# A language tower's quantized gated layer: two of six products on GpSimd, three maxima a batch, and earlier loads and scales

## The edit

- Of the six products of a batch, those of blocks 1 and 3 go another way: ScalarE evicts the up bank with its scale into `work` (`ACT.Copy`), and GpSimd multiplies that by the Silu in place. Blocks 0, 2, 4 and 5 stay with VectorE. The waits that counted six products now count two kinds.
- The absolute maxima of a batch are taken by three reductions, over block 0, blocks 1 and 2, and blocks 3 to 5, in place of six.
- ScalarE runs a Silu of one column ahead of its wait for the scales, which places the table load there.
- ScalarE's scaling of the input waits for the reciprocal alone, not for the two products behind it; the reciprocal for the down projection is made ahead of the output's scale row.

```diff
--- before.py
+++ after.py
@@ -287,6 +287,8 @@
         pq = [carve("x", [PW], BF16) for _ in range(2)]
         o_sb = [carve("x", [BK, D], F32) for _ in range(2)]
 
+        POOLED = (1, 3)
+        OURS = (0, 2, 4, 5)
         PIECES = 4
         PIECE = PW // PIECES
         SIN_STEPS = 2 * 6
@@ -305,6 +307,17 @@
 
         def rows(ap, n=NT):
             return ap.unsqueeze(1).to_broadcast([P, n, D])
+
+        def product_done(eng, s, i):
+
+            if i in POOLED:
+                after(eng, "prod_pool", 2 * s + POOLED.index(i) + 1)
+            else:
+                after(eng, "prod", 4 * s + OURS.index(i) + 1)
+
+        def three_before(s, i):
+
+            return (s, i - 3) if i >= 3 else (s - 1, i + 3)
 
         def gated_banks(i):
 
@@ -657,7 +670,12 @@
                         if i == 0:
                             after(pe, "xqT", s + 1)
                         gate, up = gated_banks(i)
-                        after(pe, "prod", IC * s + i - 2)
+                        before, j = three_before(s, i)
+                        if j in POOLED:
+                            after(pe, "up_out", 2 * before + POOLED.index(j) + 1)
+                            after(pe, "silu", IC * before + j + 1)
+                        else:
+                            after(pe, "prod", 4 * before + OURS.index(j) + 1)
                         for dst, wT in ((gate, wgT), (up, wuT)):
                             for half in range(2 if i == IF else 1):
                                 o = dst[0:P, 0:BT] if i < IF else dst[half * IR:(half + 1) * IR, 0:BT // 2]
@@ -868,7 +886,8 @@
             act.wait_ge(sem("swd_mm"), 1)
             A(swd_r[:, :], bank1[3][:, 0:D], ACT.Copy).then_inc(sem("act_weights"), 1)
 
-            act.wait_ge(sem("scale_ready"), 1)
+            A(qs[:, 12:13], cols[:, 4:5], ACT.Silu)
+            act.wait_ge(sem("input_scale"), 1)
 
             def scale_input(s):
 
@@ -888,9 +907,13 @@
                     if live(s, NB):
                         n = BT if i < IF else BT // 2
                         after(act, "gated_mm", IC * s + i + 1)
-                        after(act, "prod", IC * s + i + 1 - SILUS)
+                        act.wait_ge(sem("scale_ready"), 1)
+                        product_done(act, *three_before(s, i))
                         A(silu[:, i % SILUS, 0:n], gated_banks(i)[0][:, 0:n], ACT.Silu, scale=gscale[:, 0, i:i + 1]
                           ).then_inc(sem("silu"), 1)
+                        if i in POOLED:
+                            A(work[:, ds(s * PW + i * BT, BT)], gated_banks(i)[1], ACT.Copy, scale=gscale[:, 1, i:i + 1]
+                              ).then_inc(sem("up_out"), 1)
                 if live(t + 1, NB):
                     scale_input(t + 1)
 
@@ -1283,14 +1306,15 @@
             named(link_reduce, "amax_all")
             dve.wait_ge(sem("gmax"), 1)
             link(TT(qs[:, 2:3], qs[:, 1:2], small[:, SIG:SIG + 1], ALU.mult))
-            link(dve.reciprocal(qs[:, 4:5], qs[:, 2:3]))
+            named(dve.reciprocal(qs[:, 4:5], qs[:, 2:3]), "input_scale")
             link(TS(gscale[:, 0, :], swg[:, :], qs[:, 2:3], None, ALU.mult))
             named(TS(gscale[:, 1, :], swu[:, :], qs[:, 2:3], None, ALU.mult), "scale_ready")
 
-            def largest(s, i):
-
-                after(dve, "prod", IC * s + i + 1)
-                dve.tensor_reduce(pmax[:, ds(s * IC + i, 1)], work[:, ds(s * PW + i * BT, BT if i < IF else BT // 2)],
+            def largest(s, n, lo, hi):
+
+                for i in range(lo, hi):
+                    product_done(dve, s, i)
+                dve.tensor_reduce(pmax[:, ds(s * 3 + n, 1)], work[:, ds(s * PW + lo * BT, min(hi * BT, PW) - lo * BT)],
                                   AX.X, ALU.max, apply_absolute_value=True).then_inc(sem("pmax"), 1)
 
             def gated_dve(t, u):
@@ -1305,26 +1329,28 @@
                         after(dve, "xq_whole", t)
                         after(dve, "xqT_mm", t)
                         TS(xqb, x3s, QMAX, -QMAX - 1.0, ALU.min, ALU.max).then_inc(sem("xq"), 1)
-                    if live(s, NB):
+                    if live(s, NB) and i in OURS:
                         n = BT if i < IF else BT // 2
                         after(dve, "silu", IC * s + i + 1)
                         STT(out=work[:, ds(s * PW + i * BT, n)], in0=gated_banks(i)[1][:, 0:n],
                             scalar=gscale[:, 1, i:i + 1], in1=silu[:, i % SILUS, 0:n], op0=ALU.mult, op1=ALU.mult
                             ).then_inc(sem("prod"), 1)
-                    if live(s, NB) and i > 0:
-                        largest(s, i - 1)
+                    if live(s, NB) and i == 2:
+                        largest(s, 0, 0, 1)
+                    if live(s, NB) and i == 4:
+                        largest(s, 1, 1, 3)
                 if live(s, NB):
-                    largest(s, IC - 1)
+                    largest(s, 2, 3, IC)
 
             steps(dve, NB + 1, 2, 3, gated_dve)
 
-            dve.wait_ge(sem("pmax"), NB * IC)
-            named(dve.tensor_reduce(qs[:, 6:7], pmax[:, :], AX.X, ALU.max), "pmax_all")
+            dve.wait_ge(sem("pmax"), NB * 3)
+            named(dve.tensor_reduce(qs[:, 6:7], pmax[:, 0:NB * 3], AX.X, ALU.max), "pmax_all")
             dve.wait_ge(sem("gpmax"), 1)
             link(TT(qs[:, 8:9], qs[:, 7:8], small[:, SIG + 1:SIG + 2], ALU.mult))
+            named(dve.reciprocal(qs[:, 5:6], qs[:, 8:9]), "down_scale")
             dve.wait_ge(sem("act_weights"), 1)
             link(TS(orow[:, :], swd_r[:, :], qs[:, 8:9], None, ALU.mult))
-            named(dve.reciprocal(qs[:, 5:6], qs[:, 8:9]), "down_scale")
 
             def down_dve(t, u):
                 s, w = t - 1, (u + 1) % 2
@@ -1370,6 +1396,9 @@
                 after(pool, "const_parts", done)
                 pool.memset(dst, value).then_inc(sem("const_parts"), 1)
                 done += 1
+            pool.memset(qs[:, 10:11], 0.0).then_inc(sem("reduce_zero"), 1)
+            pool.wait_ge(sem("reduce_zero"), 1)
+            pool.partition_all_reduce(qs[:, 11:12], qs[:, 10:11], P, ABSMAX).then_inc(sem("reduce_ready"), 1)
             pool.wait_ge(sem("bias_in"), 80)
             pool.wait_ge(sem("setup_done"), 1)
 
@@ -1446,14 +1475,19 @@
             pool.wait_ge(sem("amax_all"), 1)
             pool.partition_all_reduce(qs[:, 1:2], qs[:, 0:1], P, ABSMAX).then_inc(sem("gmax"), 1)
 
-            def whole_pool(t, u):
-
-                if not isinstance(t, int) or t > 0:
+            def gated_pool(t, u):
+                s = t - 1
+                if live(t, NB) and not (isinstance(t, int) and t == 0):
                     after(pool, "x3s", t + 1)
                     pool.tensor_tensor(x3s, x3s, cols[:, 6:7].to_broadcast([P, BK * D]), ALU.subtract
                                        ).then_inc(sem("xq_whole"), 1)
-
-            steps(pool, NB, 2, 3, whole_pool)
+                for n, i in enumerate(POOLED):
+                    if live(s, NB):
+                        after(pool, "up_out", 2 * s + n + 1)
+                        tile = work[:, ds(s * PW + i * BT, BT)]
+                        pool.tensor_tensor(tile, tile, silu[:, i % SILUS, :], ALU.mult).then_inc(sem("prod_pool"), 1)
+
+            steps(pool, NB + 1, 2, 3, gated_pool)
 
             pool.wait_ge(sem("pmax_all"), 1)
             pool.partition_all_reduce(qs[:, 7:8], qs[:, 6:7], P, ABSMAX).then_inc(sem("gpmax"), 1)
```

## The program it belongs to

```python
def _act_fake_quant(x, clip_factor):
    scale = jax.nn.sigmoid(clip_factor) * jnp.max(jnp.abs(x)) / QMAX
    return jnp.clip(_ste_round(x / scale), -QMAX - 1.0, QMAX) * scale
...
    # x: 4 x 1024 x 256; w_gate, w_up: 704 x 256; w_down: 256 x 704
    xq = _act_fake_quant(x, clip_x[0])
    gate = jnp.einsum('bsh,ih->bsi', xq, _weight_fake_quant(w_gate))
    up = jnp.einsum('bsh,ih->bsi', xq, _weight_fake_quant(w_up))
    h = _act_fake_quant(jax.nn.silu(gate) * up, clip_down[0])
    return jnp.einsum('bsi,hi->bsh', h, _weight_fake_quant(w_down))
```

## Baseline

| what | value |
|---|---|
| time, median of 3 runs | 637.34 us (637.16 to 637.78) |
| the profiled execution, its own time | 637.83 us |
| its span in the trace | 636.0 us, granted TensorE clock 0.929 of full speed |
| busy, share of the span: VectorE, TensorE, ScalarE, GpSimd | 79%, 77%, 58%, 47% |
| 522 to 590 us, busy of the 68 us: VectorE, ScalarE, TensorE, GpSimd | 63.93, 49.42, 47.89, 11.78 us |
| granted clock from 512 to 522 us, and from 522 to 590 us | 0.52 and 0.92 |
| one batch of the gated stage in the steady part | 7.58 us (chain of waits, same step at 548.42 and 556.00 us) |
| last batch, from its first product to its last maximum | 572.92 to 579.97 us |
| Silu eviction of the last block (128 x 256) | 0.476 us each |
| eviction of the transposed input, L887 | 1.02 us each |
| scaling of the next input, L876 | 1.23 us each |
| subtraction of the rounding constant on GpSimd, L1453 | 1.90 us each |
| ScalarE's table load before the first Silu | 517.18 us, 1.28 us long |

### Its profile

How to read it: one execution, slowest core, us unless ns; L and a number is a source line. 1 busy time by engine, 2 the same in 40 slices (tenths; PEclk the granted TensorE clock), 3 DMA queues, 4 the chain that set the end, 5 groups by cost and what they waited for, 6 DMA issues and landing times.

```text
span 636.0 us, 15764 instructions
## 1 busy us (share of the span) xinstructions
PE 491.2 (77%) x5930; PEld 380.1 (60%) x5930; DVE 503.2 (79%) x1067; ACT 368.4 (58%) x565; POOL 297.4 (47%) x254
## 2 busy tenths in 40 slices
PE   0075898888888888875797799999999168783876
PEld 0054776777777777664687688898988023331433
DVE  8846887888888887674468889989998649997896
ACT  1436877777667777565435574464643258766630
POOL 2010466666666666562544446555565312210463
PEclk9997999999999999778799899999999669997797
DMA  5240000000000100000040000000000000000123
GB/s 137 57 161 18 19 24 25 21 20 17 16 16 16 49 0 3 1 19 18 1 162 19 18 34 18 26 24 16 33 2 2 1 1 0 0 0 2 59 73 132
DMA packets 17450, 19.99 MB, mean 31 GB/s; under 512 B 2389, under 2 KB 14466, under 8 KB 17410
## 3 DMA queue, kind: packets, MB, share of 16 engines
q1 hardware_dynamic: 17410, 19.46, 9.5%
HBM read 11.05 MB, written 4.21 MB: 24 GB/s over the span
## 4 chain that ended last, share of the span: by engine, by line
DVE 31%; PE 30%; issue 16%; ACT 12%; POOL 8%; DVEq 1%; DMA 1%; SPq 0%; ACTq 0%; POOLq 0%
PE bank L408 20%; DVE work L1048 6%; PE bank L689 3%; POOL rstd L1378 3%; PE bank L668 3%; DVE work L1311 3%; ACT work L807 3%; POOL work L1400 2%; DVE stats L1072 2%; POOL work L1397 2%; DVE work L1092 1%; DVE work L1065 1%; ACT work L752 1%; ACT work L835 1%; DVE pmax L1293 1%
## 5 line engine op out<-in xcount | busy, mean ns | idle before, releaser
L1378 POOL TENSOR_TENSOR rstd<-veps,mhalf 128x2 f32<-128x2 f32 x64 | 45.2, 714 | 114.6 <-DVE veps L1136 56.7
L408 PE MATMUL bank<-work,hid_w 128*128 128x256 f16 x768 | 88.3, 276 | 10.1 <-DVE work L1247 10.1
L1048 DVE SCALAR_TENSOR_TENSOR work<-work,bank 128x1024 f32<-128x1024 f32 x64 | 77.7, 1216 | 13.8 <-ACT work L733 12.8
L408 PEld LDWEIGHTS bank<-work,hid_w 128*128 128x128 f16 x768 | 75.8, 99 | 20.8 <-DVE work L1247 8.1
L835 ACT ACTIVATE work<-bank,b_c 128x256 f32<-128x256 f32 x128 | 51.8, 468 | 61.9 <-PE bank L408 61.9
L408 PE MATMUL bank<-hid_w,work 128*128 128x256 f16 x768 | 86.3, 273 | 0.0
L408 PEld LDWEIGHTS bank<-hid_w,work 128*128 128x128 f16 x768 | 75.2, 98 | 8.5
L408 PE MATMUL bank<-work,wqkv_hl 128*128 128x256 f16 x384 | 50.3, 284 | 14.7 <-DVE work L1092 14.7
L1174 DVE TENSOR_TENSOR work<-work 128x1024 f16<-128x1024 f32 x32 | 40.9, 1278 | 24.9 <-ACT work L840 24.8
L408 PEld LDWEIGHTS bank<-work,wqkv_hl 128*128 128x128 f16 x384 | 37.9, 102 | 21.9 <-DVE work L1092 16.0
L689 PE MATMUL bank<-wdT,x_all 128*128 128x256 bf16 x192 | 36.4, 332 | 17.9 <-DVE x_all L1338 10.0
(11 more groups left out here) (204 smaller groups left out, 1187.2 us busy)
## 6 DMA issues: line engine op xcount, KB each, us to landing
work<-x_all SPq DMA_DIRECT2D x16, 256.0 KB, 2.3
out_h<-x_all SPq DMA_DIRECT2D x7, 512.0 KB, 2.9
tokb<-in_x SPq DMA_DIRECT2D x16, 128.0 KB
tokb<-in_x SPq DMA_DIRECT2D x16, 122.0 KB
x_all<-in_w1T SPq DMA_DIRECT2D x1, 1024.0 KB, 5.1
x_all<-in_w2T SPq DMA_DIRECT2D x1, 1024.0 KB, 7.6
h_all<-in_wqkvT SPq DMA_DIRECT2D x1, 768.0 KB, 7.4
work<-in_w_down SPq DMA_DIRECT2D x1, 704.0 KB, 7.9
```

The costliest lines, as they stand in the source:

```text
L408: mm = pe.matmul(dst, lhs[a], rhs[b], start=first and n == 0, stop=last and n == 2)
L1048: STT(out=f, in0=f, scalar=1.0, in1=bank2[k][:, :], op0=ALU.min, op1=ALU.max).then_inc(sem(name), 1)
L1378: pool.tensor_tensor(rstd[:, (n - 1) % 2, :], veps[:, (n - 1) % 2, :], mhalf[:, :], ALU.pow).then_inc(sem(f"rstd{n}"), 1)
```

## On the chip

The kernel now needs 1.5% more time.

The changed kernel took 647.30 us, median of four runs (644.51 to 649.29), beside 637.28 us for the kernel before: a ratio of 1.0147, 95% interval 1.0121 to 1.0172. It is slower by about 10 us, where 9.4 us of gain were forecast.

A forecast was written before the change was run, and what follows sets the result against it. The prediction took VectorE to bound the gated stage before the change and ScalarE, at 7.0 us a batch, after it. Its terms 3.7 + 0.8 + 3.9 + 1 = 9.4 us gave 628.0 us, between 625.0 and 632.0.

The forecast's parts named there:

- the turn from the fullest engine: Gated stage: the period falls from VectorE's 7.58 us to ScalarE's 7.0 us; seven periods at 0.55 us give 3.9 us.
- The prediction's own way to a slower kernel: ScalarE waits at ten steps, period 8.2 us, library loaded again at the first real reduction: about 641 us; chance slower 0.03.
- three fixed parts of maxima: Gated batch: VectorE loses these and two products of 0.73 us, going from 7.58 to about 6.1 us.
- ScalarE's load: Gated batch: ScalarE gains two evictions at 0.69 us each, reaches an estimated 7.0 us and becomes the bound.
- GpSimd's product: Gated batch: two products of about 1.4 us each bring GpSimd to 4.7 us, which fits.
- The library load: Before the first reduction over partitions: the early reduction takes the load off the path, 3.87 less 0.13, so 3.7 us.
- The scales: Input scale no longer waits for two products of 0.24 us, down projection's for one of 0.36 us: 0.8 us.
- The move of ScalarE's table load: The table load ran while TensorE was still slow and bounding, so moving it gives nothing.
- The last batch: End of the gated stage: ends about 1 us earlier, as the last maximum, of 1,280 columns, waits for the end.

## Afterwards

### Why the prediction was wrong

**The main cause: long maxima in front of a product that frees a bank.** The kernel became 10 us slower mainly because a turn of the gated stage, one batch, takes 8.71 us in place of 7.58 us; 1.13 us over seven turns is 7.9 us. The prediction took the turn from the fullest engine: VectorE's 7.58 us less the work taken from it, so ScalarE's 7.0 us. What failed is this step; no term of it held a wait for a bank. A turn is the longest of the engines' loads only as long as no dependence across the in-order queues is longer. Here two maxima of 1.13 and 1.40 us came to stand between VectorE's product of block 4 and its product of the next batch's block 0, and that product frees the banks that TensorE, then ScalarE, then VectorE's next product of block 4 wait for. This ring of waits is 8.71 us long and no engine is full in it: VectorE works 6.3 us of a turn, ScalarE 6.8 us. Moving the one maximum of blocks 3 to 5 behind a later product, with all instructions kept, brought the turn from 8.71 to 7.25 us and the kernel to 638.34 us. The whole comparison, each turn read from the steady part:

| products | maxima | turn, us | time, us |
|---|---|---|---|
| six on VectorE | six | 7.58 | 636.74 |
| two on GpSimd | six | 7.42 | 639.55 |
| six on VectorE | three | 8.00 | 640.73 |
| two on GpSimd | three (the change) | 8.71 | 647.30 |
| two on GpSimd | three, the last one moved behind a later product | 7.25 | 638.34 |

All rows contain the early reduction, the early Silu and the new scales; the changed kernel's time was taken beside another set of runs of the kernel before (637.28 us, the others 637.53 us). Three maxima cost 0.42 us a turn with VectorE's products, and 1.29 us with products on GpSimd, where ScalarE's eviction for GpSimd stands in the ring as well. So the two main parts of the change hurt each other: neither has the 1.13 us of loss by itself.

The prediction's own way to a slower kernel (a chance of 0.03) was that ScalarE waits at each of its ten steps, with a turn of 8.2 us, and that the library is loaded again, together 641 us. It had the direction and the second load. Its waits were others: ScalarE waits at two places of a turn, 1.65 us ahead of the Silu of block 3 and 0.25 us ahead of that of block 2.

**The gain that grouping could bring was small.** The prediction counted three fixed parts of maxima as work that VectorE loses, but its 6.1 us are 7.58 us less two products of 0.73 us alone. From start to the next start the three maxima take about 0.60, 1.13 and 1.40 us, 3.1 us, and the six some 0.60 us each and 0.34 us for the half block, 3.3 us: 0.2 us a batch, against 2.5 us that came to stand in one place.

**ScalarE's load was right.** It was forecast at 7.0 us a turn and is 6.8 us; with the one maximum moved ScalarE works 6.8 us of 7.25 us and is the fullest engine. GpSimd's product took 1.27 us, forecast at about 1.4 us.

**The library load (forecast 3.7 us of gain) was wrong.** The prediction read the 3.87 us ahead of the first reduction as paid once, since the second paid 0.13 us, and had the changed kernel pay them in the setup. But in every kernel run here the reduction starts no sooner than 5.77 to 6.00 us after GpSimd's last ordinary instruction, one that is no such reduction: the first one 5.77 us after it in the kernel before and 5.92 us in the changed one, although a reduction had run at 12.66 us. The second one before was not free of this, it had 15 us of idle time to hide it in. With the products on GpSimd its last instruction ends at 586.88 us, the maximum is ready at 590.82 us, and the reduction starts at 592.75 us, 5.87 us after the product: the 1.93 us of wait are new, and with the products back on VectorE the wait was 0.13 us again. With the early reduction, the early Silu and the two scales alone the first reduction still started 6.00 us after GpSimd's last instruction, and the kernel took 636.74 us beside 637.53 us, no difference clear of noise. That these 5.8 to 6.0 us are the library's load, paid anew after ordinary work, is a reading of the timing; the profile shows no instruction in them. The Trainium skill (GPSIMD Engine Reference, section 2.1, Instruction dispatch) says that the first call of a freshly loaded kernel pays about 6 us with no instruction of its own in the profile. The trace agrees in the size.

**The scales were right:** 0.8 us forecast for both, 0.53 and 0.39 us in the trace. The move of ScalarE's table load gave nothing that the trace shows, as forecast: TensorE's granted clock is 0.50 from 511 to 520 us in both kernels, and from the second block on the first Silus wait for TensorE in both.

**The last batch (forecast 1 us of gain) was lost too.** From the scaling of the eighth batch's input to the last maximum it took 21.36 us, before 18.08 us. The last two turns, from one product of block 4 to the next, took 8.63 and 8.72 us, before 7.58 and 6.97 us: 2.8 us more. From the last product of block 4 to the last maximum's end it took 4.1 us, before 2.9 us, as the two long maxima stand there one after the other; the prediction named the last one and still expected a gain. The scaling itself came 0.75 us later in its turn, which takes that much off.

TensorE's granted clock has a part in this. It was 1.00 from 550 to 580 us and 0.80 and 0.84 in the two stretches of 5 us behind, so part of its last matmuls ran at the lower level, 1.2 GHz: two of 128 x 512 took 1.06 us in place of 0.59 us, and ScalarE waited 2.20 us ahead of the Silu of block 3, where it had waited 1.64 us in the turn before, and 0.44 us ahead of that of block 4. That is about 1.0 us of the last turn, an estimate from these waits. One earlier turn, from 533.59 to 543.22 us, took 9.63 us in place of 8.71 us, at a granted clock of 0.86 and 0.80 from 535 to 545 us. The kernel before had 1.00 from 522 to 575 us, and the kernel with the one maximum moved from 522 to 574 us. So in this profile some 2 us of the loss, by the same kind of estimate, go with a lower clock. Just ahead of both falls TensorE had waited 1.3 us for VectorE's product, but it does so in every turn; why the clock fell in these two alone is open, and so is whether it fell in the other three runs.

**The sum.** Of 11.5 us in the profiled spans the gated stage lost 11.0: 0.8 up to its first product of block 4, 9.0 in the seven turns from there to the last, and 1.2 behind it. The second reduction's wait lost 1.8 us. Against that stand 0.4 us regained at each of the two scales (at the first one net of a reduction that waited 0.15 us longer) and 0.5 us in the down projection. Giving the two products back to VectorE, taking six maxima again, or moving one maximum took 6.6 to 9.0 us of the loss away. What kept the two of them with shorter turns (7.42 and 7.25 us) from being faster than before is not separated by a run. The traces show a wait of 3.71 and 1.93 us there ahead of the second reduction, and with the one maximum moved also slower turns at the start of the stage, 9.67 and 7.57 us in place of 8.92 and 6.97 us.

### What to carry to other kernels

When work leaves the fullest engine, the new period isn't yet the load of the next one: write down the order of each queue over one turn and add up the rings through the semaphores, above all those that free buffers. A long instruction that nobody in the turn waits for (a maximum that is needed at the end) belongs behind the instructions that release other engines, and merging small ones can cost more than it saves when the merged one stands in such a ring. A wait that a second call of the same operation doesn't show may be hidden rather than gone: look at how long the engine had been idle before it.

### What the runs showed that was not expected

- The start of a reduction over partitions lies 5.77 to 6.00 us behind GpSimd's last ordinary instruction whenever nothing else holds it back longer, in all kernels run here. In the setup it was 7.77 to 8.33 us, and why it was longer there is open.
- ScalarE's plain eviction of 128 x 512 from PSUM with a scale took 0.68 us, as much as the Silu eviction's 0.69 us.
- The early reduction has no cost that the traces show: GpSimd's first work behind it starts between 36.19 and 36.64 us, before at 36.19 us, and at 506.01 us the kernel before and the changed one stood alike.
